# One list of units for all engines in the middle turns of a two-layer graph kernel

### What is the reference?

```python
q, k, v = (split_heads(x @ W + b) for W, b in ((Wq, bq), (Wk, bk), (Wv, bv)))
scores = einsum('bhqd,bhkd->bhqk', q, k) / sqrt(32) + beta * adj
probs = softmax(where(adj > 0, scores, -9e15))
x = layernorm(x + merge_heads(probs @ v))
h = x
for l in range(2):
    u_left  = h @ (h @ W_left[l].T).T / sqrt(384)
    u_right = h @ (h @ W_right[l].T).T / sqrt(384)
    u = where(upper_or_diagonal, u_left, u_right)     # entries of adj, lower ones by adj.T
    e = exp(u * weights) * adj
    ctx = (e / e.sum(-1)) @ (h @ W_lin[l].T + b_lin[l])
    h = relu(layer_norm(ctx) * ln_a[l] + ln_b[l])
return layernorm(x + h)
```

### What does the change do?

`steady_tensor`, `steady_scalar` and `steady_vector` are removed; in the middle turns every engine walks `steady()` and skips the units that do not concern it. The unit bodies, the semaphores, the buffers, the first and last turns and the orders of GpSimd and of the transfers stay.

```diff
-def steady_tensor():
-    return [
...
-        (-1, ("N", 1, 3)), (0, ("T", 2)), (0, ("T", 3)), (-1, ("N", 1, 4)), (0, ("K", 1)), (0, ("V", 0)),
-        (-1, ("N", 1, 5)), (-1, ("H", 1, 0)), (0, ("T", 4)), (-1, ("U", 1, 0)), (0, ("T", 5)), (0, ("O", 0)),
-        (0, ("T", 6)), (0, ("T", 7)), (-1, ("H", 1, 1)), (0, ("K", 2)), (0, ("V", 1)), (-1, ("U", 1, 1)),
-        (0, ("T", 8)), (-1, ("H", 1, 2)), (0, ("O", 1)), (-1, ("H", 1, 3)), (0, ("T", 9)), (0, ("T", 10)),
-        (0, ("T", 11)), (-1, ("C", 1, 0)), (-1, ("C", 1, 1)), (0, ("V", 2)), (-1, ("C", 1, 2)), (-1, ("C", 1, 3)),
-        (0, ("O", 2)), (1, ("A", 0)), (1, ("A", 1)), (1, ("A", 2)), (0, ("D", 0)), (0, ("D", 1)), (0, ("D", 2)),
...
-    ]
-def steady_scalar():
-    return [
...
-        (-1, ("N", 1, 4)), (1, ("P", 0)), (0, ("O", 0)), (0, ("Q", 4)), (-1, ("N", 1, 5)), (0, ("Q", 5)),
...
-        (0, ("E", 0, 1)), (0, ("C", 0, 0)), (0, ("C", 0, 1)), (0, ("C", 0, 2)), (0, ("C", 0, 3)), (0, ("W", 0)),
-        (0, ("W", 1)), (1, ("A", 4)), (0, ("W", 2)), (1, ("A", 5)),
-    ]
-def steady_vector():
-    return [
...
-        (0, ("H", 0, 2)), (0, ("E", 0, 0)), (0, ("H", 0, 3)), (0, ("M", 0, 1)), (0, ("E", 0, 1)), (0, ("C", 0, 0)),
-        (1, ("A", 5)), (1, ("B", 1)), (0, ("C", 0, 1)), (0, ("C", 0, 2)), (0, ("C", 0, 3)), (0, ("Y", 0)),
-        (0, ("Y", 1)), (0, ("Y", 2)), (0, ("Y", 3)), (0, ("Y", 4)), (0, ("Y", 5)), (0, ("W", 0)), (0, ("W", 1)),
-        (1, ("B", 2)), (1, ("B", 3)), (0, ("W", 2)),
-    ]
-        def over_turns(eng, unit, middle):
+        def over_turns(eng, unit):
...
-                for shift, u in middle:
+                for shift, u in steady():
...
-            over_turns(eng, unit, steady_scalar())
+            over_turns(eng, unit)
```

More of the change, by code:

```diff
@@ L462, in unit @@
                     store(g)
-            over_turns(eng, unit, steady())
+            over_turns(eng, unit)
             eng.wait_ge(st_out, 16 * G)
@@ L832, in _ @@
             eng.wait_ge(ld_w0, 4 * 16)
-            over_turns(eng, unit, steady_vector())
+            over_turns(eng, unit)
         @block.tensor
@@ L997, in _ @@
             eng.wait_ge(const_done, 4)
-            over_turns(eng, unit, steady_tensor())
+            over_turns(eng, unit)
 _OUT = ("out_dram", (G, P, GB, D))
```

### What did one profiled run look like?

One profiled execution on the slowest core, in us unless ns is written; L12 is line 12 of the kernel. 1 busy time (PEld: TensorE's weight loads), 2 busy tenths in 40 slices (PEclk: granted clock), 3 DMA queues, 4 the chain that ended last, 5 costly groups with the idle time before them and its releaser, 6 DMA issues.

```text
span 1544.1 us, 30035 instructions
## 1 busy us (share of the span) xinstructions
PE 1445.7 (94%) x10144; PEld 1222.5 (79%) x10144; DVE 1098.0 (71%) x2380; ACT 757.2 (49%) x2401; POOL 286.8 (19%) x255
## 2 busy tenths in 40 slices
PE   6699999999999999999999999999999999999874
PEld 5487888888788888878888887888888888887663
DVE  4537777777677786777777676877867687776855
ACT  1725537283553727356372744628264462826421
POOL 4201212121121212112121211211121121111110
PEclk9699999999999999999999999999999999999987
DMA  7010020100202010020201002020100202010010
GB/s 218 22 48 22 28 90 27 68 20 27 88 27 88 27 68 20 27 88 27 88 27 68 20 27 88 27 88 27 54 35 27 88 27 88 20 53 22 29 62 21
DMA packets 27339, 77.95 MB, mean 50 GB/s; under 512 B 2736, under 2 KB 15024, under 8 KB 27312
## 3 DMA queue, kind: packets, MB, share of 16 engines
q1 hardware_dynamic: 27312, 77.61, 14.7%
HBM read 52.44 MB, written 25.17 MB: 50 GB/s over the span
## 4 chain that ended last, share of the span: by engine, by line
PE 78%; DVE 7%; issue 5%; POOL 5%; ACT 2%; DMA 1%; SPq 1%; POOLq 0%; ACTq 0%; DVEq 0%
PE bank_n L841 39%; PE bank_s L841 11%; PE bank_u L973 9%; PE bank_n L983 5%; PE bank_s L892 5%; PE bank_o L905 3%; POOL hT_lo L520 2%; PE bank_s L885 2%; DVE xn L700 2%; POOL xn L497 1%; DVE hT_hi L764 1%; PE bank_o L913 1%; ACT pr L567 1%; POOL rs L504 1%; PE bank_s L925 1%
## 5 line engine op out<-in xcount | busy, mean ns | idle before, releaser
L567 ACT ACTIVATE pr<-pr,nmax 128x128 f32<-128x128 f32 x768 | 297.1, 391 | 68.4 <-DVE nmax L671 68.4
L841 PE MATMUL bank_n<-hT_hi,w_hi 128*128 128x512 f32 x576 | 242.8, 422 | 18.5 <-POOL hT_lo L520 16.8
L711 DVE TENSOR_TENSOR nT_lo<-bank_n,nT_hi 128x512 fp32r<-128x512 f32 x192 | 132.6, 691 | 165.8 <-ACT nT_hi L597 164.9
L841 PE MATMUL bank_n<-hT_hi,w_lo 128*128 128x512 f32 x576 | 232.8, 404 | 0.0
L841 PE MATMUL bank_n<-hT_lo,w_hi 128*128 128x512 f32 x576 | 232.4, 403 | 0.0
L597 ACT ACTIVATE nT_hi<-bank_n 128x512 fp32r<-128x512 f32 x192 | 114.3, 595 | 203.7 <-PE bank_n L841 202.4
L666 DVE SCALAR_TENSOR_TENSOR pr<-bank_s,bias 128x512 f32<-128x512 f32 x192 | 131.3, 684 | 60.7 <-PE bank_s L885 28.2
L841 PEld LDWEIGHTS bank_n<-hT_hi,w_hi 128*128 128x128 f32 x576 | 111.6, 194 | 54.2 <-POOL hT_lo L520 20.1
L567 ACT ACTIVATION_READ_ACCUMULATOR pr<-pr,nmax 128x1 f32 x768 | 145.8, 190 | 0.0
L671 DVE TENSOR_REDUCE nmax<-pr 128x4 f32<-128x512 f32 x192 | 131.8, 686 | 6.6
L841 PE MATMUL bank_n<-w_hi,hT_hi 128*128 128x384 f32 x384 | 133.6, 348 | 0.0
(11 more groups left out here) (103 smaller groups left out, 3115.3 us busy)
## 6 DMA issues: line engine op xcount, KB each, us to landing
cs<-xT_in SPq DMA_DIRECT2D x16, 768.0 KB, 4.3
xn<-xn_in SPq DMA_DIRECT2D x16, 768.0 KB, 4.3
out_dram<-xn SPq DMA_DIRECT2D x16, 768.0 KB, 5.4
pr<-out_dram SPq DMA_DIRECT2D x16, 768.0 KB, 4.3
out_dram<-cs SPq DMA_DIRECT2D x16, 768.0 KB, 4.4
adj<-adj_in SPq DMA_DIRECT2D x16, 256.0 KB, 4.1
adjT<-adjT_in SPq DMA_DIRECT2D x16, 256.0 KB, 3.0
hl<-wq_in SPq DMA_DIRECT2D x1, 576.0 KB, 5.6
```

The costliest lines, as they stand in the source:

```text
L567: last = eng.activation(pr[:, q % 3, b, :], pr[:, q % 3, b, :], ACT.Exp, bias=nmax[:, q % 3, b:b + 1], accum_out=rsum[:, c, b, j:j + 1])
L711: eng.tensor_tensor(nT_lo[:, m, side, :], n_banks[k % 2][:, :], nT_hi[:, m, side, :].bitcast(F32), ALU.subtract).then_inc(n_lo_ok, 1)
L841: last = eng.matmul(out, a(c), b(c), start=(c == 0 and n == 0), stop=(c == DC - 1 and n == 2))
```

### How long did it take before?

| what | value |
|---|---|
| median of three runs | 1544.83 us (1542.13 to 1549.58) |
| the profiled execution: time, span | 1545.84 us, 1544.1 us |
| PE busy | 1445.7 us (94%) |
| PEld busy | 1222.5 us (79%) |
| DVE busy | 1098.0 us (71%) |
| ACT busy | 757.2 us (49%) |
| POOL busy | 286.8 us (19%) |
| mean granted TensorE clock | 0.969 |

### What was expected?

TensorE, 94% busy, was taken to set the end, so its waits were summed: 14 turns x (1.1 us lost - 0.75 us gained) is about 5 us more, 1550 us, range 1538 to 1565.

### Faster or slower?

Change in run time: +1.3%.

The kernel with one list took 1565.49 us (median of four runs, 1563.90 to 1566.57) against 1544.75 us of the kernel before (median of four, 1542.13 to 1549.58): 1.013 times as long, 95% interval 1.0103 to 1.0156. The profiled execution took 1565.70 us, with a span of 1564.0 us.

The account below looks back on a forecast made before the run.

Parts of the forecast that it names:

- orders this tight may lose in several places: Case for a slower kernel: tightly fitted orders lose in several unnamed places, 1565 us, the top of the range.
- The turn's edge: Between turns: v evictions before the casts shorten K0's wait and start GpSimd's subtraction sooner, gaining about 0.75 us a turn.
- behind the last projection: At the turn's edge: the bias, now last on VectorE, hides behind the last projection, so it adds nothing.
- stand still for 0.8 us: End of attention: O2 right behind V2 leaves the 0.60 us copy to oT uncovered; TensorE loses about 0.8 us a turn.
- its case for a faster kernel: Projections behind O2 and the earlier residual chain absorb the losses, edge gains over 1 us a turn: 1533 us; faster 0.14.
- come 0.3 us later: Attention: ScalarE copies oT after the fourth exponential in a full chain, delaying T5 to T7 and K2 about 0.3 us.
- a stretch of about 96 us that repeats: Middle turns: they repeat a stretch of about 96 us in which TensorE hardly idles.

### Why was the prediction right in direction and four times too small?

The forecast was 5 us slower, 1550 us in a range of 1538 to 1565; the time was 20.7 us slower, 1565.49 us, half a microsecond above the top of that range. The top stood for "orders this tight may lose in several places", a case for which no path was named, and that is the case that came.

The main cause of the measured outcome: the single list no longer fits the engines to each other in three stretches of each middle turn, and the largest loss is in the attention, 0.74 us in each of 14 turns, 10.3 of the 20.8 us that the starts of TensorE's products show. With the old orders of TensorE, ScalarE and VectorE put back in that stretch alone, its loss was 0.00 us and the kernel took 1552.59 us, 1.0033 times the kernel before instead of 1.013. The loss is shared: with TensorE's old list in the middle turns the stretch still lost 0.49 us, with TensorE's and ScalarE's 0.26 us, with all three nothing. VectorE's list without the other two brought it only to 0.71 us; ScalarE's alone was not run.

Point by point, by turns in which the clock stays up:

- *The turn's edge, where one group ends and the next begins, was to gain 0.75 us a turn.* It lost 0.42. This is the step that failed, and it failed twice. First, the gain was mis-sized. With VectorE's value evictions moved ahead of its casts, the first score product K0 was to wait only for the last projection's eviction, and it does (13.6 us in 16 waits). The next product, N0, was to wait less for the last of GpSimd's three subtractions, and it does not: that wait is 16.4 us against 16.8. Before the change GpSimd stood idle for only 0.36 us ahead of that subtraction, so no more than this was to be had, and as the subtractions themselves grew longer, the three together ended just 0.12 us sooner. Second, a term was put at nothing: the mask (bias), now last on VectorE, was said to hide "behind the last projection". Its two operations run beside GpSimd's subtractions and take 1.48 + 1.63 us instead of 0.41 + 0.75, so that the first score mask starts 0.53 us after N0 (686.16 against 685.63) instead of 0.15 us after it (676.31 against 676.16). With the mask alone put back early on VectorE its operations took 0.41 + 0.75 us and the edge lost 0.13 us; with VectorE's whole old list it lost nothing. The miss at the edge, 1.17 us a turn, is 16.4 us over 14 turns, about the size of the error.
- *TensorE was to stand still for 0.8 us behind the last product with the values, V2, because the transposes of its result, O2, now follow at once.* The size was right (0.79 us a turn), but it was put into the sum whole. Further on, the transposes D0 had been waiting for the norm for 0.46 us a turn, and the earlier O2 took that wait away, so the end of the attention lost 0.38 us net. When O2 alone was put back behind the context products, TensorE's waits for such copies (oT) fell from 12.9 to 2.9 us in all, D0 waited again, and the time stayed at 1565.49 us (ratio 1.0125 against 1.013). The forecast had named such an absorption, but only as its case for a faster kernel. No run takes the remaining 0.38 us away by itself, so its cause stays open.
- *The transposes T5 to T7 and the scores K2 were to come 0.3 us later, because ScalarE copies oT inside a full row of exponentials.* The place was right, the path only in part, and the size too small. T7 comes later by 0.38 us of waiting, but in the kernel after ScalarE's row is not full: it idles for 0.29 us before the exponential that T7 needs, held by a score mask on VectorE that waits for T4, and T4 comes late chiefly because TensorE's own new order has the transposes O0 ahead of it. With TensorE's old list put back that path is gone and 0.17 us are left before T7, which go when ScalarE's list is put back too: the part of the copy. A further 0.27 us stand before T8, where the single list puts H2 and O1 in front of T8 in place of the longer U1, and some 0.1 us in small shifts.

Put together over 14 turns: 4.9 us forecast, 16.4 more at the edge, 6.2 more in the attention (0.44 a turn), 5.9 less at its end (0.42 a turn), 21.6 us in all by turns with the full clock; the mean of all turns gives 20.8. That the total came out near the range owes something to luck: the error at the end of the attention had the opposite sign of the other two. The forecast also spoke of a stretch of about 96 us that repeats; a middle turn before the change took 90.7 us on average, but the sum did not use it.

The Trainium skill has a rule for the edge: "SBUF — State Buffer", section "Who interferes with whom", says that VectorE shares one pair of ports with GpSimd as an exclusive lock, that a VectorE instruction with two SBUF inputs contends with a GpSimd instruction that reads SBUF, and that in a two-port mode whichever of the two comes first blocks the other for a whole instruction. The trace agrees: 0.41 became 1.48 us and 0.75 became 1.63 us beside two subtractions of 2.78 us in all, and both were short again when moved away from them. That the port is the reason is the page's word; the runs show the collision and its price.

### What carries over to other kernels?

When several engines walk lists of their own, each order is fitted to the others. Judge a permutation stretch by stretch, and do not expect half a set of fitted orders to give half the gain: two of three lists put back took 1586.30 us, 1.0243 times the kernel before, where none put back took 1.013 times. Price a removed or added wait only after looking at the next event downstream; the largest single new wait here, 0.79 us a turn, was worth nothing when it was taken out alone, because the engine then waited later on. And an operation of VectorE that is "off the path" has to be checked against what GpSimd does at that moment, not only against its own duration: 1.16 us of it became 3.1 us here.

### What did the runs show of the hardware?

The granted clock of TensorE falls at many turn edges, after the waits for K0 and N0 (0.86 and 0.81 us of idle time at one edge of the kernel after). Two edges of the kernel after, each from 0.4 us before the first product N0 (columns: window, its length, busy us and instructions of PE, PEld, DVE, ACT and POOL, granted clock, DMA share, GB/s):

```profile
592.50:597.50 5.00, 4.55 (x13) 3.60 (x14) 4.86 (x7) 2.17 (x10) 0.40 (x1) 0.66 0.00 0
685.20:690.20 5.00, 4.57 (x21) 3.71 (x22) 4.86 (x8) 2.59 (x12) 0.38 (x1) 1.00 0.00 0
```

In the first window part of the time was at 1.2 GHz, in the second all of it at 2.4 GHz, though both edges have the same waits ahead of them; why it falls at one and not at the other stays open. N0's products stretch from 2.21 to about 3.7 us there, but part comes back behind them: a turn with the fall took 92.63 us and one without 91.71 us after, 91.50 and 90.17 us before. In the two profiled executions it befell 7 middle turns after and 5 before, so per mean turn it cost 0.46 us after and about 0.47 us before. There the clock is no part of the loss.

The view of waits shows 11.8 us of a 19.9 us loss. "Perfetto Trace Analysis" of the Trainium skill, section "Tensor Engine Instruction (MATMUL, LD_WEIGHTS)", says that the end of a TensorE instruction is estimated and not observed. The trace agrees as far as it can: O1 and T8 stand 0.63 us apart with 0.60 us of O1 and no idle time shown between, and the same O1 was followed after 0.355 us in the kernel before. Short stalls of transposes are to be read from start to start.
